# Maxima of the scores four heads ahead, in four stacked buffers, with the weighted values ahead of the small products

### What does this kernel compute?

```python
q = (x @ wq.T).reshape(Bx, Tx, H, Dh).transpose(0, 2, 1, 3)      # H = 16, Dh = 8; k and v in the same way
attn = jnp.einsum('bhqd,bhkd->bhqk', q, k) / scale
attn = attn + slopes[None, :, None, None] * dist[None, None, :, :]
attn = jax.nn.softmax(attn, axis=-1)
out = jnp.einsum('bhqk,bhkd->bhqd', attn, v)
...
x = _layernorm(x + (out @ wo.T + bo))
h = jax.nn.silu(_tlin(x, w1_w, w1_s)) * _tlin(x, w2_w, w2_s)
h = jax.nn.gelu(_tlin(h, h1_w, h1_s), approximate=False)
h = jax.nn.gelu(_tlin(h, h2_w, h2_s), approximate=False)
x = _layernorm(x + _tlin(h, w3_w, w3_s))
```

### What does the change do?

The ps_a scores run four heads further ahead: at head k of step t they are those of head k+4 of batch t+1, or of batch t+2 from k = 12 on. For this there are four stacked buffers instead of two, filled a step earlier, and two qk_sb. The maxima are split in two bf16 parts instead of three, without GpSimd, and copied by four transfers instead of six. Their turning now uses ps_a banks, in a rotation of 18 uses over three banks; ps_b has three banks instead of two, and ps_m one instead of two. The weighted values and small products stand after heads 2, 6, 10 and 14; at each of the four places the weighted values come first. The steps begin one earlier, the loop is unrolled by four, and GpSimd splits the feed-forward weights that ScalarE and VectorE split before.

```diff
-PV_AT = (5, 9, 13)
-LAST_PV = 1
+WINDOWS = (2, 6, 10, 14)
+AHEAD = 4
+STACKS = 4
+B_BANK = (0, 1, 2, 0, 1, 2, 0, 2, 1, 0, 2, 1, 0, 2, 1, 2)
+A_USES = [*range(7), "max 0", *range(7, 15), "max 1", 15]
+A_BANKS = 3
...
+MPARTS = 2
-KB = KA + PARTS
+KB = KA + MPARTS
-        qk_sb = sb("qk_sb", [P, PARTS, 2, SEQ], BF16)
+        qk_sb = [sb(f"qk_sb{i}", [P, PARTS, 2, SEQ], BF16) for i in range(2)]
-        qk_stack = [sb(f"qk_stack{i}", [P, 2, HG, SEQ], BF16) for i in range(2)]
+        qk_stack = [sb(f"qk_stack{i}", [P, 2, HG, SEQ], BF16) for i in range(STACKS)]
-        mrow = [[sb(f"mrow{i}_{r}", [BLK * HALF, P], BF16) for r in range(PARTS)] for i in range(2)]
-        mrest = [sb(f"mrest{i}", [BLK * HALF, P]) for i in range(2)]
+        mrow = [sb(f"mrow{i}", [BLK * HALF, MPARTS, P], BF16) for i in range(2)]
-        ps_a = [ctx.enter_context(nc.psum_tensor(f"ps_a{i}", [P, 512], F32)) for i in range(3)]
-        ps_b = [ctx.enter_context(nc.psum_tensor(f"ps_b{i}", [P, 512], F32)) for i in range(2)]
+        ps_a = [ctx.enter_context(nc.psum_tensor(f"ps_a{i}", [P, 512], F32)) for i in range(A_BANKS)]
+        ps_b = [ctx.enter_context(nc.psum_tensor(f"ps_b{i}", [P, 512], F32)) for i in range(3)]
-        ps_m = [ctx.enter_context(nc.psum_tensor(f"ps_m{i}", [P, 512], F32)) for i in range(2)]
+        ps_m = ctx.enter_context(nc.psum_tensor("ps_m", [P, 512], F32))
-        STEPS = dict(first=-3, loop_from=3, loop_to=BATCH - 5, last=BATCH + 1, unroll=2)
+        STEPS = dict(first=-4, loop_from=4, loop_to=BATCH - 8, last=BATCH + 1, unroll=4)
...
+            def max_rows(b, i, hf):
+
+                wait_apart(sp, m_left, b * 2 + hf + 1, passed["sp"])
+                for r in range(MPARTS):
                     for g in range(GROUPS):
                         row = g * TILE + MROW + r
-                        dst = q_stack[par][row:row + 1, hf * HH:(hf + 1) * HH, :]
+                        dst = qk_stack[i][row:row + 1, 0, hf * HH:(hf + 1) * HH, :]
                         sp.dma_start(dst.rearrange("p h (b q) -> p (h b) q", b=BLK),
-                                     mrow[hf][r][g * HH * BLK:(g + 1) * HH * BLK, :]).then_inc(m_landed[hf], DMA)
+                                     mrow[hf][g * HH * BLK:(g + 1) * HH * BLK, r, :]).then_inc(m_landed[hf], DMA)
 
...
+                if live(t + 1, BATCH):
+                    max_rows(t + 1, (s + 1) % STACKS, 0)
+                if live(t + 3, BATCH):
+                    wait_apart(sp, spilled, (t + 4) * len(SPILLS) * DMA, passed["sp"])
+                    if live(t - 1, BATCH):
+                        wait_apart(sp, scores_b, t * HEADS, passed["sp"])
+                    if isinstance(t, int) and t + 3 < STACKS:
+                        sp.wait_ge(rows_laid[t + 3], 2)
+                    stack((s + 3) % STACKS, 1 - par)
...
+            def wait_a(t, use):
+
+                before, last = a_before(t, use)
+                if isinstance(last, str):
+                    if live(before + 1, BATCH):
+                        wait(pe, m_left, (before + 1) * 2 + int(last[-1]) + 1)
+                else:
+                    b, h = a_slot(before, last)
+                    if live(b, BATCH):
+                        wait(pe, max_done, b * HEADS + h + 1)
+
...
             def scores(t, s, k):
 
-                in_a, in_b = live(t + 1, BATCH), live(t, BATCH)
+                b_a, h_a = a_slot(t, k)
+                i_a = (s + (1 if k < HEADS - AHEAD else 2)) % STACKS
+                in_a, in_b = live(b_a, BATCH), live(t, BATCH)
                 if in_a:
-                    if k % HALF == 0:
-                        wait(pe, stacked[k // HALF], (t + 2) * GROUPS * DMA)
-                    wait(pe, max_done, a_released(t + 1, k))
+                    if h_a == 0:
+                        wait(pe, stacked, (b_a + 1) * GROUPS * DMA)
+                    wait_a(t, k)
                 if in_b:
                     if k % HALF == 0:
-                        wait(pe, m_landed[k // HALF], (t + 1) * PARTS * GROUPS * DMA)
-                    wait(pe, exp_done, t * HEADS + k - 1)
+                        wait(pe, m_landed[k // HALF], (t + 1) * MPARTS * GROUPS * DMA)
+                    wait(pe, exp_done, b_released(t, k))
                 for half in range(BLK):
                     if in_a:
-                        score_max(t + 1, 1 - s, k, half)
+                        score_max(i_a, h_a, k, half)
                     if in_b:
-                        score_exp(t, s, k, half)
+                        score_exp(s, k, half)
                 for sub in range(2):
                     if in_a:
-                        mm_a = add_corner(ps_a[A_BANK[k]], k % GROUPS, 0, sub)
+                        mm_a = add_corner(ps_a[a_bank(k)], h_a % GROUPS, 0, sub)
                     if in_b:
-                        mm_b = add_corner(ps_b[k % 2], (k ^ 1) % GROUPS, 1, sub)
+                        mm_b = add_corner(ps_b[B_BANK[k]], (k ^ 1) % GROUPS, 1, sub)
                 if in_a:
...
+            def turn_max(t, hf):
+                use = f"max {hf}"
+                wait_a(t, use)
+                wait(pe, max_done, (t + 1) * HEADS + (hf + 1) * HALF)
+                pe.transpose(ps_a[a_bank(use)][0:BLK * HALF, 0:P], negmax[:, hf, :, :, :].rearrange("p g h a -> p (g h a)"),
                              id_sb[:]).then_inc(mT_done, 1)
...
                     scores(t, s, k)
-                    if k == 1 and live(t, BATCH):
-                        wait(pe, qk_left, min(t + 3, BATCH) if isinstance(t, int) else t + 3)
-                        turn_max(ps_m[0], t, 1)
-                    if k == 1 and live(t - 2, BATCH):
-                        wait(pe, oT_copied, t - 1)
-                        for qb in range(BLK):
-                            mm = pe.matmul(ps_m[1][:, qb * D:(qb + 1) * D], oT_sb[:, qb * P:(qb + 1) * P], wo_sb[:],
-                                           start=True, stop=True)
-                        mm.then_inc(wo_done, 1)
-                    if k == 5 and live(t - 1, BATCH):
-                        wait(pe, o_copied, t)
-                        wait(pe, res_done, t - 1)
-                        for qb in range(BLK):
-                            for j in range(2):
-                                mm = pe.transpose(ps_m[1][:, (qb * 2 + j) * P:(qb * 2 + j + 1) * P],
-                                                  o_sb[:, j, qb * P:(qb + 1) * P], id_sb[:])
-                        mm.then_inc(o_turned, 1)
-                    if k == 5 and live(t + 3, BATCH):
-                        wait(pe, xT_landed, (t + 4) * DMA)
+                    if k == WINDOWS[0]:
+                        if live(t - 1, BATCH):
+                            pv(t - 1, 1 - par, 3)
                         if live(t, BATCH):
-                            wait(pe, m_left, t * 2 + 2)
-                        else:
-                            wait(pe, qk_left, t + 3)
-                        if isinstance(t, int) and t == FIRST:
-                            pe.wait_ge(wq_scaled, 1)
-                        project(1 - s, 0, wqs_sb)
-                    if k == 9 and live(t + 1, BATCH):
-                        wait(pe, normed, t)
-                        wait(pe, xv_landed, (t + 2) * DMA)
-                        for tb in range(BLK):
-                            mm = pe.matmul(ps_m[1][:, SEQ + tb * D:SEQ + (tb + 1) * D], xv_sb[1 - s][:, tb * P:(tb + 1) * P],
-                                           wv_sb[:], start=True, stop=True, skip_group_check=True)
-                        mm.then_inc(v_done, 1)
-                        turn_max(ps_m[1], t + 1, 0)
-                    if k == 13 and live(t - 1, BATCH):
-                        wait(pe, normed, t)
+                            project_v(t, par)
+                        if live(t - 2, BATCH):
+                            project_out(t)
+                    if k == WINDOWS[1]:
+                        if live(t, BATCH):
+                            pv(t, par, 0)
                         if live(t + 1, BATCH):
-                            wait(pe, v_copied, t + 2)
-                            wait(pe, m_left, (t + 1) * 2 + 1)
-                        for qb in range(BLK):
-                            mm = pe.transpose(ps_m[1][:, qb * P:(qb + 1) * P], o_norm[:, qb, :], id_sb[:])
-                        mm.then_inc(oT_done, 1)
-                    if k == 13 and live(t + 3, BATCH):
-                        project(1 - s, 1, wk_sb).then_inc(qk_done, 1)
-                    if k in PV_AT and live(t, BATCH):
-                        pv(t, s, PV_AT.index(k))
-                    if k == LAST_PV and live(t - 1, BATCH):
-                        pv(t - 1, 1 - s, 3)
+                            turn_max(t, 0)
+                        if live(t - 1, BATCH):
+                            turn_o(t)
+                    if k == WINDOWS[2]:
+                        if live(t, BATCH):
+                            pv(t, par, 1)
```

(182 more changed lines are left out.)

181 lines of the change are left out of this document (64 added, 117 removed).

### What does the profiler show before the change?

The page is one execution under the profiler, slowest core; times in us unless marked ns, Lnnn a source line. Parts: engine busy times, 40 slices in busy tenths (PEclk is TensorE's granted clock), DMA queues, the critical chain, the costliest instruction groups (busy, mean ns, idle before and its releaser), DMA issues. The chain is left out here.

```text
span 1018.4 us, 26080 instructions
## 1 busy us (share of the span) xinstructions
PE 842.7 (83%) x8322; PEld 588.0 (58%) x8322; DVE 682.4 (67%) x1405; ACT 614.8 (60%) x1102; POOL 237.6 (23%) x405
## 2 busy tenths in 40 slices
PE   1787787887887877878878877689999999999995
PEld 0454454555554544545545544468888888888884
DVE  3577676766766766766766766266677776777664
ACT  3165555555555564655555556367787777777773
POOL 2213332433333333333333323200000001000010
PEclk9998999999999998998998999799999999999998
DMA  4444443443443343434434442010111111111101
GB/s 144 117 123 111 111 120 101 115 121 103 110 133 104 108 124 112 109 113 114 115 104 115 116 126 62 22 37 22 32 41 42 36 37 31 31 46 37 31 22 42
DMA packets 116234, 84.95 MB, mean 83 GB/s; under 512 B 15904, under 2 KB 103072, under 8 KB 116192
## 3 DMA queue, kind: packets, MB, share of 16 engines
q1 hardware_dynamic: 115312, 81.52, 28.6%
q0 software_dynamic: 880, 2.88, 0.9%
HBM read 50.01 MB, written 33.55 MB: 82 GB/s over the span
## 5 line engine op out<-in xcount | busy, mean ns | idle before, releaser
L636 DVE TENSOR_REDUCE negmax<-ps_a 128x2 f32<-128x512 f32 x512 | 333.6, 685 | 158.9 <-PE ps_a L412 157.6
L558 ACT ACTIVATE probs<-ps_b 128x512 f32<-128x512 f32 x512 | 282.3, 597 | 257.7 <-PE ps_b L412 255.6
L397 PE MATMUL ps_a<-qk_stack 52*128 52x256 bf16 x1024 | 198.7, 284 | 131.5 <-DMA qk_stack<-mrow 67.8
L405 PE MATMUL ps_b<-qk_stack 55*128 55x256 bf16 x1024 | 196.5, 282 | 5.4 <-DMA qk_stack<-mrow 3.2
L397 PEld LDWEIGHTS ps_a<-qk_stack 52*128 52x128 bf16 x1024 | 67.1, 96 | 224.1 <-issue 113.2
L453 PE MATMUL ps_o<-probs,v_aug 128*32 128x256 f32 x2048 | 151.0, 417 | 0.0
L412 PE MATMUL ps_a<-corner_sb,eye_sb 64*128 64x128 bf16 x1024 | 144.8, 225 | 0.0
L412 PE MATMUL ps_b<-corner_sb,eye_sb 64*128 64x128 bf16 x1024 | 143.5, 222 | 0.0
L888 ACT ACTIVATE gelu_f<-ps_r,sc 128x512 f32<-128x512 f32 x128 | 88.2, 689 | 79.4 <-PE ps_r L829 71.8
L412 PEld LDWEIGHTS ps_a<-corner_sb,eye_sb 64*128 64x128 bf16 x1024 | 100.3, 99 | 8.3
L826 PE MATMUL ps_r<-g1h,h_hi 128*128 128x512 f32 x256 | 101.9, 398 | 2.3 <-DVE g1l L953 2.3
(11 more groups left out here) (101 smaller groups left out, 1430.3 us busy)
## 6 DMA issues: line engine op xcount, KB each, us to landing
qk_stack<-qk_scratch SPq DMA_DIRECT2D x128, 192.0 KB, 3.4
qk_scratch<-qk_sb SPq DMA_DIRECT2D x64, 192.0 KB, 2.2
qk_scratch<-qk_sb SPq DMA_DIRECT2D x64, 128.0 KB, 2.1
qk_stack<-mrow SPq DMA_DIRECT2D x384, 2.0 KB
xT_sb<-in_xT SPq DMA_DIRECT2D x32, 128.0 KB, 2.7
xv_sb<-in_xT SPq DMA_DIRECT2D x32, 128.0 KB, 3.3
x_sb<-in_x SPq DMA_DIRECT2D x32, 128.0 KB, 2.2
qk_scratch<-qk_sb SPq DMA_DIRECT2D x64, 64.0 KB, 1.8
```

The source lines that it names most:

```text
L397: pe.matmul(ps_a[A_BANK[h]][:, qb * SEQ:(qb + 1) * SEQ], q_stack[par][rows_of, j, qb * P:(qb + 1) * P], k_stack[par][rows_of, j, :], start ...
L405: pe.matmul(ps_b[k % 2][:, kb * SEQ:(kb + 1) * SEQ], k_stack[par][rows_of, j, kb * P:(kb + 1) * P], q_stack[par][rows_of, j, :], start=(kb ...
L558: nc.scalar.activation(probs[:, h % HALF, :], ps_b[k % 2][:], ACT.Exp, scale=slope[h]).then_inc(exp_done, 1)
L636: nc.vector.tensor_reduce(negmax[:, k // HALF, k % GROUPS, k % HALF // GROUPS, :], ps_a[A_BANK[k]][:].rearrange("p (b k) -> p b k", b=BLK) ...
```

### How long did it take before?

| | before |
|---|---|
| time, median of 3 runs (lowest to highest) | 1023.34 us (1020.26 to 1025.95) |
| the profiled execution: time, span | 1020.23 us, 1018.4 us |
| TensorE (PE) busy | 842.7 us, 83% of the span |
| VectorE (DVE) busy | 682.4 us, 67% |
| ScalarE (ACT) busy | 614.8 us, 60% |
| GpSimd (POOL) busy | 237.6 us, 23% |
| mean granted TensorE clock | 0.962 of full speed |

### What happened to the run time?

The kernel now needs 6.4% less time.

| | before | after |
|---|---|---|
| time, median | 1024.07 us (4 runs, 1020.26 to 1025.95) | 957.44 us (4 runs, 956.27 to 959.73) |
| ratio, 95% interval | | 0.9357 (0.9324 to 0.9389) |
| the profiled execution's span | 1018.4 us | 957.9 us |
| mean granted TensorE clock | 0.962 | 0.966 |
| TensorE, VectorE, ScalarE busy | 842.7, 682.4, 614.8 us | 825.2, 664.9, 620.9 us |

The kernel is 66.6 us faster by the medians; the two profiled executions, from which all rows come, differ by 60.5 us. Of the three engines in the table none lost more than 18 us of busy time, so what went is mainly idle time. Here are the windows of the changed kernel, in the columns of the earlier trace rows; the feed-forward stage now begins at about 600 us.

A forecast was written before the change was run, and what follows sets the result against it. No engine was taken as full in attention; TensorE's waits for maxima and exponentials stretched each batch to 18.5 us. Saving 2.65 us times 31 batches, 82 us, less about 6 us, gave 1023 - 76 = 947 us, between 928 and 980.

The forecast's parts named there:

- The wait for the maxima's rows goes, 2.46 us a batch: Attention stage, TensorE: its wait for the row maxima landing in qk_stack, 2.46 us a batch, was taken as gone.
- The lead gives some 3 us and more of slack: Attention: ten heads instead of seven, about one microsecond each, give 3 us and more against waits of 1.5 us on average.
- A third ps_b bank, with the later weighted values, takes half of 1.40 us a batch: Attention: TensorE's wait for exponentials that free the ps_b banks, 1.40 us a batch, was to fall by about half.
- The new waits for VectorE cost 0.5 us a batch: Attention: turned maxima holding ps_a banks and one ps_m for all small products were to add 0.5 us a batch.
- A batch takes about 15.8 us: Attention: time per batch after the change, from 18.5 us before, still above TensorE's 14.6 us of work.
- Start and end give back 6 us: Four more heads of maxima before the first exponential and the new first step were to lose about 6 us.
- the sum 76 us: Whole kernel: the forecast gain, 1023 - 76 = 947 us, all in attention, with the feed-forward stage unchanged.
- The rival: Attention: one ps_m and shared ps_a banks chain TensorE, each batch gains 3 us, about 1035 us; chance of slower 0.04.

### Why was the prediction right in its time, and where its steps missed?

The main cause of the gain is the shorter chain behind the turned maxima: splitting them in two bf16 parts instead of three takes two GpSimd products and two of six transfers out of it. Put alone into the kernel before, it took 960.4 us, ratio 0.9361, where the whole change has 957.4 us and 0.9357. Which of the two, the GpSimd products or the transfers, weighs more was not separated. All else in the change is a gain and a loss of nearly the same size.

- **The wait for the maxima's rows goes, 2.46 us a batch.** Right in the main. TensorE's wait for them fell from 20.0 to 1.0 us between 300 and 450 us, and from 60.0 to 10.9 us between 60 and 560 us. The prediction added up the shorter chain and the four heads of lead and did not say which was needed. The shorter chain alone, in the kernel before, left 0.8 us of it between 60 and 560 us.
- **The lead gives some 3 us and more of slack.** This step failed: the lead alone did not take the wait away. (Its ten heads instead of seven lie between the turning of the maxima and their use, not between their last head and the use.) The changed kernel with the maxima in three parts again, so with the lead and the long chain, still waited 14.1 us for the rows between 300 and 450 us and took 1003.8 us. The prediction counted heads of TensorE's time and not the place of the transfers in SyncE's program: at the one place looked at, the parts stood 2.6 us ready while SyncE issued four other transfers.
- **A third ps_b bank, with the later weighted values, takes half of 1.40 us a batch.** Mis-sized: with the bank alone taken away from the changed kernel laid out without its loop, the time went from 913.7 to 950.8 us, 1.2 us for each of 31 batches, not 0.7. The 1.40 us was read beside the wait for the rows; once that was gone, with two parts alone, the wait for exponentials was 19.2 us in 150, or 2.2 us a batch.
- **The new waits for VectorE cost 0.5 us a batch.** Mis-sized: in the changed kernel they are 8.2 + 3.9 us in 8.4 batches, 1.4 us each (268 products of 32 a batch in 150 us), and 0.9 us each with no loop.
- **A batch takes about 15.8 us.** Right with the loop taken out, where the mean is 15.5 us, and wrong for the changed kernel, whose mean is 17.0 us. The prediction gave the unrolling by four no term. At each of four returns of the loop TensorE stood still twice with no releaser in the profile (6.7 to 7.1 us together) and ran slower behind it. Laid out with no loop the changed kernel took 913.7 us, so the loop costs 44 us; the kernel before with only its body lengthened from two steps to four took 1067.5 us, 41 us more.
- **Start and end give back 6 us.** This did not come. The first exponential started at 45.2 us against 45.6, and outside the stretch from the second to the last projection of values the span shrank from 454.1 to 447.7 us.

So the sum 76 us came near the measured 66.6 us by luck, because errors cancelled. Without its loop the changed kernel gained 110 us by the medians. Between the profiled executions it is 105 us: 3.3 us for each of 30 batches (18.8 to 15.5), where the prediction had 2.65, and 6 us outside them, where it had 6 us lost. The loop's return, left out of the sum, then took 44 us back. The order at the four places had no term either: putting the small products ahead of the weighted values again costs 23 us with no loop (936.3 against 913.7 us), as the turning of the maxima then waits for VectorE. The rival, one ps_m and shared ps_a banks costing 3 us a batch, did not come: those waits were 1.4 us.

That the pairs of stops belong to the return of a long body is shown by those two runs. That they are the fetching of instructions is argued and not seen directly. Stops in pairs come at returns of a four-step body and go with the jump, the kernels with a two-step body have no stop over 1 us in the loop that lacks a releaser, and the instruction queue moved 1.20 MB with the four-step body and 0.41 MB with the two-step one. The queue alone doesn't prove it, as laid out straight the kernel moves 1.05 MB too and shows only single stops of 2.2 us and less in its batches; what differs is that nothing jumps back. The Trainium skill, in "Runtime: NRT & Kernel Launch", section "Instruction fetch mechanics", states that instructions are fetched ahead in sequence in 16 KiB blocks, that TensorE holds 2048 of them, and that a taken branch whose target lies outside the current window of two such blocks stops the engine until the target is fetched. The trace agrees with the blocks: 73 packets for 1.20 MB are 16.4 KB each. An estimate of the bodies: 1768 products in 8.4 batches are 211 a batch, with as many weight loads about 420, so 840 in a body of two steps and 1690 in one of four. A window of two blocks, 512 instructions by that page, would be too small for the two-step body as well, which shows no such stops. By the page's figure of 2048 the waits and register instructions between them, which this estimate leaves out, would have to be some 360 in four steps for the body to outgrow what is held; that was not measured, and no body of another length was run in the changed kernel.

### What carries over to other kernels?

When an engine waits for the end of a chain of small steps, first shorten the chain; an earlier start helps only as far as the queue that issues its transfers, in program order, is free at that time. Count the instructions of a loop body before unrolling it: the kernel before took 41 us more with four steps in the body than with two, and the changed kernel 44 us less with no loop than with four steps. At a place where several products stand together, put first the ones whose inputs have long been ready, so that their time covers the wait of the others.

### What was not expected of the hardware?

- A return to the start of a long loop body stopped TensorE twice, 3.93 and 3.06 us at one return, 5 us apart. Nothing in the profile is named as the releaser.
- Stops of a few microseconds cost more than themselves. Behind the pair at 393 and 398 us the weighted values of a batch took 1.93 us instead of 1.07, at a granted clock of 0.50, the lower of TensorE's two levels, 1.2 and 2.4 GHz. Between 300 and 450 us the granted clock was 0.97 with a wait of 1.75 to 2.5 us in each batch (0.93 in the same kernel between 150 and 300 us, with waits of the same size), 0.93 with the pair of stops every fourth batch, and 1.00 in each of the three changed kernels without a loop and with two parts alone in the kernel before.
- A transfer of 2 KB cost 0.68 us of SyncE's queue (2.73 us for four, 4.09 us for six), and transfers of 128 KB 0.34 to 0.38 us: here the size didn't set the price of issuing.
